# Narrower waits for the turned image, and separate DMAs for the high and low probabilities of a row tile

## The diff under test

TensorE's wait for x_landed at the start of a pair asks for all quarters of the image in work only, not for the newest quarter; a wait before q_bank in the second half asks for one quarter less. GpSimd's wait for y_made before it writes x_nat asks for the image before only. The turn of a row tile becomes two DMAs, high part and low part, the high part issued on probs_high. VectorE's first add_out of a half moves behind the joins, next to the second.

```diff
--- before.py
+++ after.py
@@ -214,14 +214,17 @@
 
                 f = 2 * k + half
                 q = u + 2 * row
-                sp.wait_ge(probs_split, 2 * (2 * f + u) + row + 1)
+                sp.wait_ge(probs_high, 2 * (2 * f + u) + row + 1)
                 if u == 0 and row == 0 and later:
                     sp.sem_inc(sp_begun, 1)
                     sp.wait_ge(y_made, 2 * (f - 2) + 2)
                 sp.sem_inc(sp_begun, 1)
-                dst = probs_t[:, half].rearrange("p i j q -> p (i j) q")[:, :, q * P:(q + 1) * P]
-                src = probs_n[:, row].rearrange("p i n -> p (i n)")
-                sp.dma_start_transpose(dst, src).then_inc(probs_turned[row], 16)
+                for part_ in range(2):
+                    if part_:
+                        sp.wait_ge(probs_split, 2 * (2 * f + u) + row + 1)
+                        sp.sem_inc(sp_begun, 1)
+                    sp.dma_start_transpose(probs_t[:, half, part_, :, q * P:(q + 1) * P],
+                                           probs_n[:, row, part_, :]).then_inc(probs_turned[row], 16)
 
             def turn_unit(k, half, u, later):
                 for row in range(2):
@@ -436,11 +439,11 @@
                 f = 2 * k + half
                 n = 2 * f + u
                 first = not later and not half and not u
-                landed = 32 * (PAIRS - HEADS) if last_image else 32 * k
                 if u == 0:
                     pe.wait_ge(q_split, f + 1)
                     if not half and later:
-                        pe.wait_ge(x_landed, landed)
+
+                        pe.wait_ge(x_landed, 32 * HEADS * (k // HEADS))
 
                 if first:
                     pe.wait_ge(a_split, 4)
@@ -457,8 +460,8 @@
                     mm.then_inc(y_made, 1)
                 if u == 1 and (later or half):
                     k_of = k if half else k - 1
-                    pe.wait_ge(probs_turned[0], 32 * f)
-                    pe.wait_ge(probs_turned[1], 32 * f)
+                    pe.wait_ge(probs_turned[0], 64 * f)
+                    pe.wait_ge(probs_turned[1], 64 * f)
                     pe.wait_ge(xn_split, HEADS * (k_of // HEADS) + 4)
                     if later:
                         pe.wait_ge(y_split, 2 * (f - 2) + 1)
@@ -524,8 +527,9 @@
                         pe.wait_ge(m_kept, HEADS)
                     else:
                         pe.wait_ge(wv_kept, HEADS)
-                    if half and later:
-                        pe.wait_ge(x_landed, landed)
+                    if half and later and not last_image:
+
+                        pe.wait_ge(x_landed, 32 * (k - 1))
                     q_bank(k + half, 1 - half, 0)
                     q_bank(k + half, 1 - half, 1)
                 if u == 1 and (later or half):
@@ -623,7 +627,7 @@
                 n = 2 * (2 * k + half) + u
                 q = u + 2 * row
                 act.wait_ge(exp_bias_ready, 2 * n + row + 1)
-                act.wait_ge(probs_turned[row], 16 * n)
+                act.wait_ge(probs_turned[row], 32 * n)
                 act.activation(probs_n[:, row, 0, :], score[:, row, :], ACT.Exp, bias=exp_bias[:, row:row + 1],
                                scale=exp_scale[:, half:half + 1]).then_inc(probs_high, 1)
                 act.activation(score[:, row, :], score[:, row, :], ACT.Exp, bias=exp_bias[:, row:row + 1],
@@ -898,8 +902,6 @@
                     y_part(f - 2, 0)
                 if u == 1 and not (last and half):
                     q_part(f + 1, 1 - half)
-                if u == 1 and later:
-                    add_out(k - 1, f - 2, half, 0)
                 join_22(n)
                 join_21(n)
                 if u == 0:
@@ -912,6 +914,7 @@
                 if not later and half and u == 0:
                     image_max(5)
                 if u == 1 and later:
+                    add_out(k - 1, f - 2, half, 0)
                     add_out(k - 1, f - 2, half, 1)
 
             def pair(k, later, last):
@@ -1042,7 +1045,8 @@
                 pool.tensor_tensor(t_nat[:, 1].rearrange("p b q -> p (b q)"), sums, t_hi,
                                    ALU.subtract).then_inc(t_split, 1)
                 if later:
-                    pool.wait_ge(y_made, 4 * k)
+
+                    pool.wait_ge(y_made, 4 * HEADS * (k // HEADS))
                 else:
                     pool.wait_ge(maxima_taken, B - FIRST - 1)
                 hi = x_nat[:, bass.ds(par, 1), 0].rearrange("p a b q -> p (a b q)")
```

## The computation

```python
def reference(x, W_qkv, W_out, b_out):            # x 8x32x32x256, 4 heads, all float32
    xf = x.reshape(B, -1, C)                       # 8 images of 1024 tokens, C = 256
    qkv = jnp.einsum('bnc,cd->bnd', xf, W_qkv).reshape(B, -1, h, 3 * C)
    q, k, v = jnp.split(qkv, 3, axis=-1)
    atten = jax.nn.softmax(jnp.einsum('bihd,bjhd->bijh', q, k) * C ** (-0.5), axis=2)
    res = jnp.einsum('bijh,bjhd->bihd', atten, v).reshape(B, -1, h * C)
    return (jnp.einsum('bnd,dc->bnc', res, W_out) + b_out + xf).reshape(B, H, W, C)
```

## Baseline

| | |
|---|---|
| time, median of 3 (lowest to highest) | 1716.05 us (1714.06 to 1717.59) |
| the profiled execution: its time, its span | 1713.87 us, 1712.1 us |
| granted TensorE clock, mean | 0.991 |
| busy: TensorE, VectorE, ScalarE, GpSimd | 1627.6 (95%), 1128.2 (66%), 961.6 (56%), 614.9 (36%) us |
| main DMA queue, share of the 16 engines | 51.2% |
| turns of probabilities (probs_t), count, median from issue to landing | 256, 4.3 us |
| turns of the image from x_nat and from t_nat, the same | 28 and 28, 3.4 and 3.1 us |

### Its profile

One profiled execution on the slowest core, in us unless ns is written; L12 is line 12 of the kernel. 1 busy time (PEld: TensorE's weight loads), 2 busy tenths in 40 slices (PEclk: granted clock), 3 DMA queues, 4 the chain that ended last, 5 costly groups with the idle time before them and its releaser, 6 DMA issues. The chain is left out here.

```text
span 1712.1 us, 31295 instructions
## 1 busy us (share of the span) xinstructions
PE 1627.6 (95%) x8212; PEld 809.0 (47%) x8212; DVE 1128.2 (66%) x2249; ACT 961.6 (56%) x1434; POOL 614.9 (36%) x656
## 2 busy tenths in 40 slices
PE   5879999999999999999999999999999999999998
PEld 4434444444444444444444444444444444444454
DVE  6776666666666666666666666666666666666764
ACT  2646556556556556556556556556556556556553
POOL 3442344332344332344332344332344332322120
PEclk8989999999999999999999999999999999999999
DMA  9335544555544555545545555545544555544544
GB/s 297 69 68 96 101 86 86 97 111 119 102 86 86 122 110 95 101 86 110 122 86 96 109 101 110 98 86 119 102 86 86 97 112 95 101 74 90 106 86 87
DMA packets 615813, 174.49 MB, mean 102 GB/s; under 512 B 592112, under 2 KB 614768, under 8 KB 615792
## 3 DMA queue, kind: packets, MB, share of 16 engines
q1 hardware_dynamic: 615792, 174.24, 51.2%
HBM read 16.91 MB, written 8.39 MB: 15 GB/s over the span
## 5 line engine op out<-in xcount | busy, mean ns | idle before, releaser
L347 PE MATMUL ps<-x_turn,q_t 128*128 (+1 forms) x2688 | 654.8, 382 | 67.1 <-DMA x_turn<-t_nat 43.5
L396 PE MATMUL ps<-probs_t,x_nat 128*128 128x512 f16 x3072 | 715.1, 379 | 1.1 <-DMA probs_t<-wqk 1.0
L774 DVE TENSOR_TENSOR wqk<-score,wqk 128x1024 f16<-128x1024 f32 x256 | 329.8, 1288 | 312.7 <-ACT score L629 312.5
L627 ACT ACTIVATE wqk<-score,exp_bias,exp_scale 128x1024 f16<-128x1024 f32 x256 | 316.8, 1237 | 367.5 <-DVE exp_bias L834 367.5
L396 PEld LDWEIGHTS ps<-probs_t,x_nat 128*128 (+1 forms) x3072 | 300.6, 98 | 351.4 <-issue 3.3
L347 PEld LDWEIGHTS ps<-x_turn,q_t 128*128 128x128 f16 x2688 | 258.0, 98 | 395.1 <-issue 70.7
L620 ACT ACTIVATE wqk<-ps 128x512 f32<-128x512 f32 x384 | 226.2, 589 | 333.8 <-PE ps L347 333.6
L984 POOL TENSOR_TENSOR q_s<-q_s 128x256 f32<-128x256 f32 x64 | 51.5, 804 | 840.4 <-ACT q_s L607 840.3
L629 ACT ACTIVATE score<-score,exp_bias,exp_scale 128x1024 f32<-128x1024 f32 x256 | 314.6, 1229 | 0.0
L806 DVE CUSTOM_DVE_ANT_0 score<-wqk,ps 128x512 f32<-128x512 f32 x256 | 175.3, 685 | 110.7 <-ACT wqk L620 68.2
L806 DVE CUSTOM_DVE_ANT_0 score<-wqk,ps,row_max 128x512 f32<-128x512 f32 x256 | 191.0, 746 | 70.5 <-PE ps L347 44.1
(11 more groups left out here) (87 smaller groups left out, 666.9 us busy)
## 6 DMA issues: line engine op xcount, KB each, us to landing
x_res<-in_x_dram SPq DMA_DIRECT2D x8, 1024.0 KB, 7.0
out_dram<-x_res SPq DMA_DIRECT2D x7, 1024.0 KB, 4.9
probs_t<-wqk SPq DMA_TRANSPOSE x256, 4.3
wqk<-in_L_conv_W_qkv_dram SPq DMA_DIRECT2D x4, 512.0 KB, 6.7
x_turn<-in_x_dram SPq DMA_DIRECT2D x2, 1024.0 KB, 12.5
wv<-in_L_conv_W_qkv_dram SPq DMA_DIRECT2D x2, 512.0 KB, 11.1
wo<-in_L_conv_W_out_dram SPq DMA_DIRECT2D x1, 1024.0 KB, 11.3
x_nat<-in_x_dram SPq DMA_DIRECT2D x1, 1024.0 KB, 13.1
```

The lines of the kernel that those rows point to most:

```text
L347: mm = pe.matmul(ps[:, bank, :], q_t[:, half, l, left, u * P:(u + 1) * P], x_blocks(k, g, r, n, c), start=(begin and (l, r) == (0, 0)), st ...
L396: mm = pe.matmul(ps[:, Y_BANK + c, :], lhs, probs_t[:, half_of, r, j, :], start=(j == 0 and (l, r) == (0, 0)), stop=(j == JT - 1 and (l, r ...
L627: act.activation(probs_n[:, row, 0, :], score[:, row, :], ACT.Exp, bias=exp_bias[:, row:row + 1], scale=exp_scale[:, half:half + 1]).then_ ...
L774: dve.tensor_tensor(probs_n[:, row, 1, :], score[:, row, :], probs_n[:, row, 0, :], ALU.subtract).then_inc(probs_split, 1)
```

## A guess before measuring

The prediction took TensorE to bound the kernel, its matmuls busy for 1627.6 of 1712.1 us. Its terms summed to 1716 - 32 - 9 - 3 - 1 = 1671 us; it predicted 1672 us, range 1664 to 1685.

## On the chip

The kernel now needs 3.1% less time.

| | before | after |
|---|---|---|
| time, median of 4 (lowest to highest) | 1716.27 us (1714.06 to 1717.59) | 1663.84 us (1662.42 to 1664.29) |
| ratio, 95% interval | | 0.9694 [0.9678, 0.9711] |
| span of the profiled execution | 1712.1 us | 1662.5 us |
| busy: TensorE | 1627.6 us | 1617.9 us (97%) |
| turns of probabilities, from issue to landing | 256, 4.3 us | 512, 3.1 us |

The kernel is 52.4 us faster.

A forecast was written before the change was run, and what follows sets the result against it.

The forecast's parts named there:

- the pairs of the last image: Last pairs, already without the wait: half 1 follows half 1 after 49.63 us, and TensorE waits for nobody there.
- The prediction's 32 us for this part: TensorE's waits for the turned image at pair starts: 20 of 27 go, at 1.61 us each, 32 us.
- Nothing should take their place: At the pair starts whose wait goes, no other wait of TensorE was to appear.
- I take 0.15 a half, 60 halves: 9 us: Moved first add to x_res: VectorE releases product "3" some 0.8 us earlier, gaining 0.15 us a half, 9 us.
- 3 us: The seven waits that stay shrink by about 0.5 us each, as the turn issued just before has half the bytes.
- about 1 us: End of the kernel: the last turn lands about 1 us earlier.
- GpSimd's narrowed wait only makes x_nat ready sooner: GpSimd's wait for y_made: x_nat is ready sooner, which SyncE did not wait for; no gain counted.
- The strongest way to slower: Half-size DMAs cost as much as whole ones, low parts land late: 1 us in each of 62 halves, 1733 us; slower 0.04.

## Looking back

### Why the time fell further than predicted

The main cause of the 52.4 us is the narrowed wait of TensorE for the turned image. By itself it took the kernel from 1717.45 to 1684.99 us, 32.5 us. TensorE had stood still at the start of the pairs (an image and a head) 2 to 28 until the newest quarter of the next image had landed, though it needs that quarter only when the image changes. The prediction argued from the pairs of the last image, which had no such wait, that TensorE would then run through; in the changed kernel it does, and no wait for the turned probabilities appeared with or without the split, but for 1.0 us at the end without it.

The prediction's 32 us for this part, 20 of 27 waits of 1.61 us, came out partly by luck, since two errors cancel. By the distance between matmul starts each wait cost 1.78 us, not 1.61. And "Nothing should take their place" did not hold for the narrowed waits by themselves: at each of the 20 starts 0.27 us stayed that had been hidden in the wait. They went only when the add was moved as well.

The step that failed is the size of the moved add: "I take 0.15 a half, 60 halves: 9 us". VectorE adds an earlier result to x_res and joins the block products of the scores. The move puts its first add behind the joins, so that it writes sooner the tile that product "3" (the last block product of a unit's scores) waits for. With the waits narrowed and one turn per row tile it was worth 14.4 us (1684.99 without the move, 1670.57 with it); putting the add back into the full change cost 18.0 us. The term was read from the kernel before, where only one of its two parts can be seen:
- In the middle of a pair product "3" followed the 12 short matmuls ahead of it after 1.51 us where 1.31 is unhindered. This part is 0.2 us, 30 times, 6 us, and the prediction had it nearly right.
- At the start of a pair the DMA wait came right behind product "3" and covered the rest. With the DMA wait gone and the add still ahead of the join in the otherwise full change, product "3" starts 0.22 us late (median) and the matmuls behind it another 0.31 us later. That is 0.53 us at 14 of the 20 starts and 0.38 at the other six, 9.7 us. Moving the add in the kernel before alone gained only 5.6 us, which shows the cover.

The rest of the 18.0 us is 0.8 in the seven starts that keep a wait, 0.8 in the middle of pair 1 and 0.5 at the starts of pairs 29 to 31.

The second part of those 0.53 us is time in which TensorE's loads wait for issue. At a pair's start the loop's branch and the register instructions of the next pair stand between product "3" and product "1". The Trainium skill, "Perfetto Trace Analysis", section "Sequencer Loop", has the sequencer execute control instructions itself and push engine instructions into a queue. A late product "3" could keep the sequencer from running ahead; this is argued, not shown. The runs agree in place: with the add back in the changed kernel, the delay is at the loop's start (2.25 us where 1.94 is unhindered), absent in the middle of a pair (1.95), and absent at the start of the last pair, which stands outside the loop (1.95, with product "3" held there too, 1.43). It was not isolated further; why the pairs 29 and 30 show only 0.1 us of it or less is open.

The second mis-sized term is the split, "3 us" in the seven waits and "about 1 us" at the end. With one turn per row tile again the changed kernel took 1670.57 us, 6.7 us more, 5.4 of them in the seven waits: the split shortens each by 0.77 us, not 0.5. The mechanism was as told. SyncE issues in order, so the image's quarter goes out behind the turn of a row tile, and an issue takes 1.23 us (median) for half a tile, 1.84 us for a whole one.

"GpSimd's narrowed wait only makes x_nat ready sooner" was right for the time, which was 1663.38 us with that wait wide again, but not for the engines. With the narrowed wait GpSimd's write of x_nat meets VectorE's subtraction for the probabilities, and the one that begins second takes longer. With the add back ahead of the join, starts of pairs behind such an early write have 1.53 us up to product "3"; starts behind a pair in which that write is not early have 1.42. How the delay travels to the join was not followed. With the add behind the joins all these starts have 1.31.

By the distances between matmul starts the whole is as follows. From the 12 short matmuls to product "3" and from there to the matmuls of probabilities and image behind products "1" and "2", the start of a pair took 1.41 + 3.73 = 5.14 us before. After, 20 starts take 1.31 + 1.94 us, 1.89 less each, 38 us; 7 starts with a shorter wait take 1.31 + 3.04 = 4.35 us, 0.79 less each, 5.5 us. 30 middles gain 0.2 us each, 6 us. The end, from the start of product "3" in the last half to the end of the span, goes from 51.3 to 50.3 us, 1 us. That is 50.5 us by medians; the starts summed one by one give 0.5 more, and the middle of pair 1 and the starts of pairs 29 to 31 another 1.0.

The parts taken alone, 32.5 for the waits, 18.0 for the add and 6.7 for the split, are 57 us. Taken one after the other they are 32.5, then 14.4 for the add, then 6.7 for the split: 53.6 us, and the 1.2 us above 52.4 are the difference between the two medians of the kernel before (1717.45 and 1716.27). The add costs 3.6 us more in the full change than with one turn per row tile because it delays the starts more there: 1.53 us up to product "3" behind GpSimd's early writes in place of 1.41, and 0.16 us more at the starts that keep a wait.

The strongest way to slower, half-size DMAs as dear as whole ones, did not come about: half a tile landed 3.1 us after issue, a whole one 4.3.

### What to carry to other kernels

A long wait covers the small ones beside it. Before pricing a second part of a change by the gaps of the old trace, ask what those gaps become once the first part has taken the long wait away, and look where a held instruction is followed by a loop's own instructions.

Price TensorE's waits by distances between matmul starts, against a place where nothing holds them. Where one queue issues all DMAs in order, a DMA that is waited for can also be hurried by shortening the one ahead of it: halving the turn ahead took 0.77 us off each of seven waits.

### What the runs showed of the hardware

In pairs 2 to 28 a wait on a matmul right ahead of the loop's start costs more than the same wait in the middle of a pair: 0.22 + 0.31 us against 0.21 us. At the starts of pairs 29 and 30, where product "3" is held by 0.11 us, the second part is 0.11 and 0.05 us.

GpSimd and VectorE slow each other when the one makes x_nat while the other works on operands in SBUF. Two stretches of the changed kernel with the add back, without and with GpSimd's instruction beside VectorE's subtraction:

```profile
685.32 1.23 DVE L778 TENSOR_TENSOR wqk<-score,wqk 128x1024 f16<-128x1024 f32 x1 [1.13 <-ACT score L633]
```
```profile
735.18 1.76 DVE L778 TENSOR_TENSOR wqk<-score,wqk 128x1024 f16<-128x1024 f32 x1 [1.14 <-ACT score L633]
```
```profile
734.71 1.16 POOL L1058 TENSOR_TENSOR x_nat<-stage,x_nat 128x512 f32 x1 [0.19 <-POOL x_nat L1055]
```

The same subtraction takes 1.76 us in place of 1.23; GpSimd had begun at 734.71 and ended at 735.87. Where VectorE begins first, GpSimd is the slower one. In the changed kernel:

```profile
577.86 1.22 DVE L778 TENSOR_TENSOR wqk<-score,wqk 128x1024 f16<-128x1024 f32 x1 [1.57 <-ACT score L633]
578.06 2.04 POOL L1057 TENSOR_TENSOR x_nat<-stage,x_nat 128x512 f32 x1 [0.19 <-POOL x_nat L1054]
```

This instruction of GpSimd takes 2.05 us (median of 28) in the changed kernel, and 1.16 us with GpSimd's wait wide again, where the longest of the 28 is 1.16. The Trainium skill, "SBUF — State Buffer", section "Who interferes with whom", names one pair of ports that the two share under an exclusive lock. The trace agrees: in each case the one that begins first keeps its time (1.16 and 1.22 us), and the second loses 0.53 us with an overlap of 0.69, and 0.88 us with an overlap of 1.02.

Two profiled executions can differ at the start. These are the same 12 matmuls in the kernel before and in the kernel after:

```profile
28.05 2.75 PE L361 MATMUL ps<-x_turn,a_w 128*128 128x512 f16 x12 [1.64 <-DVE x_turn L756]
```
```profile
28.11 4.72 PE L364 MATMUL ps<-x_turn,a_w 128*128 128x512 f16 x12 [1.50 <-DVE x_turn L760]
```

From 27 to 33 us the granted clock was 1.00 in the kernel before, the 2.4 GHz level, and 0.57 in the kernel after, for the most part the 1.2 GHz level. Ahead of these matmuls TensorE had done the same work in both and stood idle for 1.64 and 1.50 us. By 114 us the kernel after was 2.4 us behind, so its gain from there on, 52.0 us, is larger than the difference of the two spans, 49.6 us.
